# Expert layers of a mixture-of-experts tower by pairs of tiles: first layer with the weights stationary, its result transposed as it is made

## The chip, the cores and the metric

The program runs on one core of one Trainium2 chip. The time is what the device takes for one execution, in microseconds (us). The core has a matrix engine (TensorE, PE in the profile; its weight loads are PEld), a vector engine (VectorE, DVE), an activation engine (ScalarE, ACT), a general one (GpSimd, POOL) and an engine that only issues transfers (SyncE, SP). They run beside each other and meet in semaphores.

## The reference, cut to what matters

1,024 tokens of 256 features come out of a patch embedding and a gated scan over 16 positions. What the change touches is the last layer, a mixture of four experts of which each token uses the two with the highest router probability:

```python
rh = gelu(x @ rW1 + rb1)                      # exact gelu, no approximation
probs = softmax(rh @ rW2 + rb2)
weights, indices = top_k(probs, 2)
for e in range(4):
    xi = x * token_mask[..., e:e + 1]
    h = gelu(xi @ We1[e] + be1[e])            # 256 -> 1024
    yo = h @ We2[e] + be2[e]                  # 1024 -> 256
    out = out + yo * combine_w[..., e:e + 1]
return residual + out
```

The router sees all tokens before their experts are known. An expert computes its own tokens only.

## The kernel before, in words

**Tiles.** Token and expert pairs (2,048 of them) are sorted by expert into 19 tiles of 128 rows, each of one expert. As the rows are only known at run time, the kernel works out tables: for each tile its expert (`e_of_tile`), the 128 rows to fetch (`gather_idx`), where to add them (`scatter_idx`) and their weights (`slot_w`). The first `NA` = 5 tiles come from the first half of the tokens alone (`first_positions`, `first_slots`, `first_tiles`, L777 to L830), so that they can start early. The other 14 come from a second table, worked out on VectorE between the steps of the first tiles: `second_weights` (L832), `second_starts` (L843), `second_positions` (L857), `second_slots` (L875), `second_lanes` (L901), `second_map` (L907) and `second_tiles` (L914). In these, `then` (L579) is a wait for the instruction just issued.

**Precision.** Every product is made of three: each operand is split into a high part, rounded to fp32r, and the rest. `three` (L1020 to L1022) issues high x high, high x low and low x high. ScalarE writes the high part and VectorE subtracts it to get the low one (`lo_part`, L591).

**One tile, in steps.** `gather` (L343, GpSimd) fetches 128 rows of the normalised input into `xg`. `turn_in` (L1250, TensorE) transposes them (two transposes) into bank 3; `xg_high` (ScalarE, L386) and `xg_low` (VectorE, L591) split them. `up_proj` (TensorE) makes the first layer: the tile's input is stationary, 512 columns of the expert's weights move, twelve matmuls in banks 4 and 5. `evacuate` (VectorE, L948) adds the bias, a row for all 128 lanes, into `hpre`. `turn` (TensorE, L1278) transposes `hpre` by eight transposes into banks 6 and 7. `gelu` (ScalarE, L538 and L539) is applied to them twice, once into `hT_raw` and once, rounded, into `hT_hi`; `split` (VectorE) makes `hT_lo`. `down_proj` (TensorE) makes the second layer: 24 matmuls, with `hT` stationary and 256 columns of weights moving. `result` (VectorE, L968) adds the second bias, `weigh` (ScalarE, L546) multiplies by the weights of the rows, and an indirect transfer that adds in memory (`scatter`, L377, GpSimd) writes them out.

**Order.** TensorE's order is written out by hand and software-pipelined over three tiles: first layer of tile i, input transposes of i+1, transposes of i-1, second layer of i-2. Steps 0 to 3 are written out with the second table between them, steps 4 to 17 are a loop over two tiles on TensorE, VectorE and ScalarE, and the last three are written out again. The expert's number is a register, loaded from `e_of_tile` before the steps that use it (`value_load`), and addresses the weights.

```python
for i in range(4):
    up_proj(i, i % 2, i == 0)
    ...
with pe.Fori(FULL.start // 2, FULL.stop // 2) as m:
    for par in range(2):
        i = 2 * m + par
        up_proj(i, par, False)
        turn_in(i + 1, 1 - par, m + 1 + par)
        turn(i - 1, 1 - par, False)
        down_proj(i - 2, par, False)
```

**GpSimd's queue.** Gathers run up to five tiles ahead of the scatters, in one queue. A scatter waits for the one before it to have landed (`scattered`), so that no two add to the same row at once. `y_w` has two buffers, so `weigh(j)` waits until scatter j-2 has landed.

Of the kernel before, what the change touches and what calls it, by code (L numbers as in the profile page):

```python
# [21 lines left out]
NA = -(-(TOPK * HT - E * (P - 1)) // P)  # L22
NAP = NA + NA % 2
NT = NA + (TOPK * TOKENS - NA * P + E * (P - 1)) // P
TILE_BITS = P.bit_length() - 1
# [12 lines left out]
C_COLS = C_NEGHALF + G  # L38
# [6 lines left out]
def tower(nc, xT, w1, w2, b2, bw, cw, gw, gb, rw1, rb2, we1, be1, we2, be2, vecs, consts, out):  # L45
# [77 lines left out]
    unused = place("unused", [8], 207.5)  # L123

# [12 lines left out]
    def row(at, *specs):  # L137
# [18 lines left out]
    (full, ntile, taken, left, start, shiftb, fix, base, reach, e_f, fixed, pos, selpos, isb, isa, psum2, pos2, w2s,  # L156
     slot_no, hi2, lo2, oh_hi, tab, padz) = row(
        RT, ("full", [E, G], f32), ("ntile", [E], f32), ("taken", [E], f32), ("left", [E], f32), ("start", [E], f32),
        ("shiftb", [E], f32), ("fix", [E], f32), ("base", [E], f32), ("reach", [NTP, E - 1], f32), ("e_f", [NTP], f32),
        ("fixed", [E, GH], f32), ("pos", [2, E, GH], f32), ("selpos", [2, E, GH], f32), ("isb", [2, E, GH], f32),  # L160
# [15 lines left out]
    xg = place("xg", [2, D], 203.75)  # L176

# [40 lines left out]
    y_ok, yw_ok, scattered = sem("y_ok"), sem("yw_ok"), sem("scattered")  # L218
    dve_step = sem("dve_step")
# [17 lines left out]
    FULL = range(4, 18)  # L237

    with nc.Block() as block:

        @block.sync
        def _(sp):
# [27 lines left out]
            for k in range(2):  # L270
# [5 lines left out]
                if k == 0:  # L276
                    sp.wait_ge(proj_done, G)
                    sp.dma_start(be1_bc[:, :, :], be1.partition_broadcast(P)).then_inc(be_in, 16)

        @block.gpsimd  # L280
        def _(pool):
# [61 lines left out]
            def gather(j):  # L343
                if j >= NT:
                    return
                if j >= 2:
                    pool.wait_ge(gathered[j % 2], 16 * (j // 2))
                    pool.wait_ge(xgT_done, j - 1)
                nc.gpsimd.indirect_dma_start(  # L349
                    out=xg[:, j % 2, :], out_offset=None, in_=xn_rows[:, :],  # L350
                    in_offset=bass.IndirectOffsetOnAxis(ap=gather_idx[:, j:j + 1], axis=0),
                ).then_inc(gathered[j % 2], 16)

# [11 lines left out]
            gather(4)  # L365
# [6 lines left out]
            for j in range(NT):  # L372
                gather(j + 5)
                if j >= 1:
                    pool.wait_ge(scattered, 16 * j)
                pool.wait_ge(yw_ok, j + 1)
# [991 lines left out]
```

## Time and profile before

| | |
|---|---|
| median of 3 runs | 222.13 us (221.07 to 222.20) |
| the profiled execution's own time | 223.08 us |
| its span in the profile | 221.3 us |
| granted clock of TensorE, mean | 0.97 |
| TensorE busy | 204.7 us (93%), 1,234 matmuls |
| VectorE busy | 131.2 us (59%) |
| ScalarE busy | 110.8 us (50%) |
| GpSimd busy | 91.5 us (41%) |

The own time of the profiled execution holds its span and 1.8 us around it. Busy time is the union of an engine's instructions. Matmuls overlap in the records: one is listed with 0.28 or 0.39 us, while the next starts 0.12 or 0.23 us after it. For TensorE the distance from start to start is therefore what an instruction costs, and the same holds, to a lesser degree, for ScalarE and VectorE. A wait is listed as idle time before an instruction, with what ended it.

### The profile page before, as it was taken

The page shows a single profiled execution, that of the slowest core. Times are in us where ns is not written, and L with a number is a line of the kernel's source. Part 1 is how long each engine was busy: PE and PEld are TensorE (multiplying, and loading weights), DVE is VectorE, ACT ScalarE, POOL GpSimd, SP SyncE. Part 2 cuts the span into 40 slices and gives each one's busy share as a digit, 9 for nine tenths or more (in the row PEclk, how much of TensorE's full clock was granted, in tenths as well). Part 3 has the DMA queues.
Part 4 walks back from the last instruction along what each step waited for, and adds up shares of the span by engine and source line. Part 5 has one row for each costly group of instructions (what it writes and reads, how often), then busy time and mean ns, then how long its engine had stood idle before and what let it go on. Part 6 is the DMA issues. An engine that isn't in the chain of part 4 may idle for free.

```text
span 221.3 us, 4441 instructions
## 1 busy us (share of the span) xinstructions
PE 204.7 (93%) x1234; PEld 176.1 (80%) x1237; DVE 131.2 (59%) x317; ACT 110.8 (50%) x200; POOL 91.5 (41%) x94
## 2 busy tenths in 40 slices
PE   7899999899989999989999999999999999999900
PEld 2578776786868887868999999999999999999900
DVE  1678986689556788885654555554555555455300
ACT  4678667988592454405454345453344543354500
POOL 0000999999820720506544223443324442112340
PEclk9999999999967999999999999999999999999995
DMA  5999970999997110001531122221223211222222
GB/s 174 330 345 357 417 277 1 320 349 353 341 242 128 47 53 0 0 27 29 78 48 26 35 47 47 47 27 24 44 47 47 47 21 26 24 24 28 24 24 24
DMA packets 16940, 25.18 MB, mean 114 GB/s; under 512 B 1601, under 2 KB 13121, under 8 KB 16801
## 3 DMA queue, kind: packets, MB, share of 16 engines
q1 hardware_dynamic: 12080, 18.99, 24.8%
q0 software_dynamic: 4704, 6.03, 17.4%
q8 instruction: 6, 0.10, 0.2%
q14 instruction: 6, 0.04, 0.1%
q10 hardware_dynamic: 144, 0.01, 0.1%
HBM read 20.31 MB, written 4.72 MB: 113 GB/s over the span
## 4 chain that ended last, share of the span: by engine, by line
PE 70%; DMA 7%; issue 6%; DVE 5%; ACT 5%; POOL 3%; SPq 1%; POOLq 0%; DVEq 0%
PE bank L1020 15%; PE bank L1022 15%; PE bank L1021 15%; PE bank L1278 6%; DMA out_rows<-y_w,scatter_idx 3%; PE bank L1164 2%; DMA xg<-xn_rows,gather_idx 2%; ACT xn L439 2%; DMA w_raw<-in_w 2%; PE bank L1250 2%; PE bank L1165 2%; PE bank L1137 2%; PE bank L1047 2%; PE bank L1168 2%; PE bank L1080 2%
## 5 line engine op out<-in xcount | busy, mean ns | idle before, releaser
L377 POOL DMA_INDIRECT out_rows<-y_w,scatter_idx x19 | 30.3, 1594 | 66.3 <-ACT y_w L546 59.9
L1020 PE MATMUL bank<-w2e_hi,hT_hi 128*128 x152 | 44.5, 293 | 0.1
L1022 PE MATMUL bank<-w2e_hi,hT_lo 128*128 x152 | 43.0, 283 | 0.0
L1021 PE MATMUL bank<-w2e_lo,hT_hi 128*128 x152 | 43.0, 283 | 0.0
L948 DVE TENSOR_TENSOR hpre<-bank,be_bc 128x512 f32<-128x512 f32 x38 | 26.1, 691 | 27.4 <-PE bank L1022 25.9
L591 DVE TENSOR_TENSOR hT_lo<-hT_raw,hT_hi 128x512 fp32r<-128x512 f32 x38 | 26.1, 692 | 16.4 <-ACT hT_hi L539 16.4
L1020 PE MATMUL bank<-w1e_hi,xg_hi 128*128 x76 | 30.4, 400 | 0.5 <-DVE xg_lo L591 0.5
L1021 PE MATMUL bank<-w1e_lo,xg_hi 128*128 x76 | 29.8, 392 | 0.0
L1022 PE MATMUL bank<-w1e_hi,xg_lo 128*128 x76 | 29.7, 391 | 0.0
L1020 PEld LDWEIGHTS bank<-w2e_hi,hT_hi 128*128 128x128 f32 x152 | 29.1, 192 | 0.2 <-issue 0.2
L1021 PEld LDWEIGHTS bank<-w2e_lo,hT_hi 128*128 128x128 f32 x152 | 29.2, 192 | 0.0
L349 POOL DMA_INDIRECT xg<-xn_rows,gather_idx x19 | 20.3, 1068 | 21.4 <-DVE scatter_idx L921 7.5
L1022 PEld LDWEIGHTS bank<-w2e_hi,hT_lo 128*128 128x128 f32 x152 | 29.1, 191 | 0.0
L546 ACT ACTIVATE y_w<-y,slot_w 128x256 f32<-128x256 f32 x19 | 9.7, 511 | 37.1 <-DVE y L968 34.4
L386 ACT ACTIVATE xg_hi<-bank 128x256 fp32r<-128x256 f32 x19 | 7.3, 384 | 36.0 <-PE bank L1250 36.0
L538 ACT ACTIVATE hT_raw<-bank 128x512 f32<-128x512 f32 x38 | 22.8, 600 | 3.3 <-PE bank L1278 1.9
L539 ACT ACTIVATE hT_hi<-bank 128x512 fp32r<-128x512 f32 x38 | 22.9, 603 | 0.0
L293 POOL TENSOR_TENSOR w1e_lo<-w1e_raw,w1e_hi 128x256 fp32r<-128x256 f32 x32 | 22.8, 748 | 0.0
L1278 PE MATMUL bank<-cst,hpre 128*128 128x128 f32 x152 | 19.7, 272 | 0.0
L1020 PEld LDWEIGHTS bank<-w1e_hi,xg_hi 128*128 128x128 f32 x76 | 14.3, 188 | 3.8 <-issue 1.3
L1278 PEld LDWEIGHTS bank<-cst,hpre 128*128 128x128 f32 x152 | 17.2, 140 | 0.1
L1022 PEld LDWEIGHTS bank<-w1e_hi,xg_lo 128*128 128x128 f32 x76 | 14.3, 188 | 3.2
(196 smaller groups left out, 356.3 us busy)
## 6 DMA issues: line engine op xcount, KB each, us to landing
w1e_raw<-in_we SPq DMA_DIRECT2D x4, 1024.0 KB, 12.2
w2e_raw<-in_we SPq DMA_DIRECT2D x4, 1024.0 KB, 9.4
x_raw<-in_xT SPq DMA_DIRECT2D x12, 256.0 KB, 5.2
be_bc<-in_be SPq DMA_DIRECT2D x1, 2048.0 KB, 8.5
out_rows<-h SPq DMA_DIRECT2D x2, 512.0 KB, 6.8
xn_rows<-xn SPq DMA_DIRECT2D x2, 512.0 KB, 7.3
w2e_lo<-in_we POOLq DMA_DIRECT2D x2, 512.0 KB, 6.9
w_raw<-in_w SPq DMA_DIRECT2D x6, 128.0 KB, 4.5
```

The source lines that it names most:

```text
L293: ins = nc.gpsimd.tensor_tensor(w1e_lo[:, e, c, s], w1e_raw[:, e, c, s], bf(w1e_hi[:, e, c, s]), ALU.subtract)
L349: nc.gpsimd.indirect_dma_start(out=xg[:, j % 2, :], out_offset=None, in_=xn_rows[:, :], in_offset=bass.IndirectOffsetOnAxis(ap=gather_idx[ ...
L377: nc.gpsimd.indirect_dma_start(out=out[:, :], out_offset=bass.IndirectOffsetOnAxis(ap=scatter_idx[:, j:j + 1], axis=0), in_=y_w[:, j % 2, ...
L538: nc.scalar.activation(hT_raw[:, par, 4 * n:4 * n + 4], src, ACT.Gelu)
L539: nc.scalar.activation(hT_hi[:, par, 4 * n:4 * n + 4], src, ACT.Gelu).then_inc(gelu_ok, 1)
L546: nc.scalar.activation(y_w[:, par, :], y[:, par, :], ACT.Copy, scale=slot_w[:, bass.ds(j, 1)]).then_inc(yw_ok, 1)
L591: V.tensor_tensor(dst, src, bf(hi), ALU.subtract).then_inc(done, 1)
L948: V.tensor_tensor(hpre[:, par, n * 512:(n + 1) * 512], bank[4 + n][:, :], be1_bc[:, bass.ds(e, 1), n * 512:(n + 1) * 512].squeeze(1), ALU. ...
L1020: T.matmul(dst, st_hi, mv_hi, start=first, stop=False)
L1021: T.matmul(dst, st_hi, mv_lo, start=False, stop=False)
L1022: return T.matmul(dst, st_lo, mv_hi, start=False, stop=last)
L1278: ins = T.transpose(bank[6 + n][:, rows(c)], hpre[:, par, hc * P:(hc + 1) * P], ident)
```

## The change

Of the 19 tiles, the first `NA` = 4 (5 before) and the last `NS` = 3 still go singly, and the twelve between them go as six pairs of tiles of one expert each. The tables are laid out for that: each expert's tiles after the first ones are counted, as many as possible are put in pair slots, and the rest in single slots or pair slots that stay over. `second_starts` has 20 vector instructions for that (6 before), `second_positions` 10 (9 before), `second_map` one more, `second_weights` two more.

A pair's first layer is turned round. The weights are the stationary operand and the inputs of both tiles, 256 columns, move, so that the result comes out transposed in banks 4 to 7, and `evacuate` and `turn` are not used for it. The expert's weights of the first layer are copied from their place by expert to a fixed one, `w1s_hi` by ScalarE and `w1s_lo` by VectorE, in four quarters each. The bias is a column for each 128 hidden features (`be1_cols`, a new transfer on SP's queue), added by the activation. Gelu is applied in pieces of 256 columns: eight into `pT_raw` and eight into `pT_hi` for a pair. `pT` and `w1s` have one buffer each, the gathered inputs `xp` two.

The loops are gone: all steps are written out. The hand-written orders of all engines change, GpSimd's too: gathers of tiles 4 and 5 now stand behind the second table.

```diff
-NA = -(-(TOPK * HT - E * (P - 1)) // P)
+NA = 4
+NS = 3
+NPAIR = (NT - NA - NS) // 2
+FIRST_S = NA + 2 * NPAIR
...
+    xp = place("xp", [2, 2, D], 160.75)
+    xp_hi = place("xp_hi", [DC, 2 * P], 164.75, f32r)
+    xp_lo = place("xp_lo", [DC, 2 * P], 166.75, f32r)
+    w1s_hi = place("w1s_hi", [DC, HID], 179.75, f32r)
+    w1s_lo = place("w1s_lo", [DC, HID], 152.75, f32r)
+    pT_hi = place("pT_hi", [HC, 2 * P], 187.75, f32r)
...
+                    sp.dma_start(be1_cols[:, :, :], be1c.rearrange("p (e c) -> p e c", e=E)).then_inc(cols_in, 16)
```

GpSimd's order:

```diff
+            gather(0)
...
+            gather(3)
...
+            pool.wait_ge(idx_ok, 3)
+            pool.wait_ge(xn_stored[1], 16)
+            gather(NA)
+            gather(NA + 1)
...
+            scatter(0)
+            gather(NA + 2)
+            gather(NA + 3)
+            for j in range(1, NA):
+                scatter(j)
+            for m in range(NPAIR):
+                for j in (NA + 2 * m, NA + 2 * m + 1):
+                    if j + 4 < NT:
+                        gather(j + 4)
+                scatter(NA + 2 * m)
+                scatter(NA + 2 * m + 1)
+            for j in range(FIRST_S, NT):
+                scatter(j)
```

ScalarE's new steps and order:

```diff
+            def pair_rows(m):
+
+                e = act.value_load(e_of_tile[0:1, NA + 2 * m:NA + 2 * m + 1], min_val=0, max_val=E - 1)
+                for b in range(4):
+                    act.wait_ge(pair_up, 4 * m + b + 1)
+                    if b == 0:
+                        act.wait_ge(down_done, NA + 2 * m)
+                    for dst in (pT_raw, pT_hi):
+                        for c in range(2):
+                            ins = nc.scalar.activation(dst[:, 2 * b + c, :], bank[4 + b][:, c * 2 * P:(c + 1) * 2 * P], ACT.Gelu,
+                                                       bias=be1_cols[:, bass.ds(e, 1), 2 * b + c:2 * b + c + 1].squeeze(1))
+                    ins.then_inc(pair_gelu, 1)
...
+                for b in range(4):
+                    if m >= 1:
+                        act.wait_ge(pair_up, 4 * (m - 1) + b + 1)
+                    q = slice(b * 2 * P, (b + 1) * 2 * P)
+                    hi_part(w1s_hi[:, :, q], bf(w1e_hi[:, bass.ds(e, 1), :, q].squeeze(1)), w1s_hi_ok)
...
+            gelu(2)
             act.wait_ge(idx_ok, 2)
+            weigh(0)
+            weigh(1)
+            gelu(3)
+            act.wait_ge(emap_ok, 1)
+            chosen_high(0)
+            xp_high(0)
+            weigh(2)
+            act.wait_ge(cols_in, 16)
+            for m in range(NPAIR):
+                pair_rows(m)
+                if m + 1 < NPAIR:
+                    xp_high(m + 1)
+                    chosen_high(m + 1)
+                if m == 0:
+                    weigh(NA - 1)
+                if m + 1 < NPAIR:
+                    weigh(NA + 2 * m)
+                    weigh(NA + 2 * m + 1)
```

VectorE's new steps and order:

```diff
+            def chosen_low(m):
...
+                    V.tensor_copy(w1s_lo[:, :, q], bf(w1e_lo[:, bass.ds(e, 1), :, q].squeeze(1))).then_inc(w1s_lo_ok, 1)
...
+            def pair_split(m):
+                for b in range(4):
+                    dve.wait_ge(pair_gelu, 4 * m + b + 1)
+                    q = slice(2 * b, 2 * b + 2)
+                    lo_part(pT_lo[:, q, :], pT_raw[:, q, :], pT_hi[:, q, :], pair_lo_ok)
...
+            result(0, e0)
+            split(2)
+            e = chosen_low(0)
+            result(1, e1)
+            split(3)
+            result(2, e2)
+            xp_low(0)
+            result(3, e3)
+            for m in range(NPAIR):
+                pair_split(m)
+                if m + 1 < NPAIR:
+                    xp_low(m + 1)
+                    following = chosen_low(m + 1)
+                    result(NA + 2 * m, e)
+                    result(NA + 2 * m + 1, e)
+                    e = following
```

TensorE's new steps and order:

```diff
+            def pair_up_proj(m):
+
+                pe.wait_ge(xp_ok, m + 1)
+                for b in range(4):
+                    if m >= 1:
+                        pe.wait_ge(pair_gelu, 4 * (m - 1) + b + 1)
...
+                    pe.wait_ge(w1s_hi_ok, 4 * m + b + 1)
+                    pe.wait_ge(w1s_lo_ok, 4 * m + b + 1)
+                    for hc in (2 * b, 2 * b + 1):
+                        dst = bank[4 + b][:, hc % 2 * 2 * P:(hc % 2 + 1) * 2 * P]
+                        for c in range(DC):
+                            hs = slice(hc * P, (hc + 1) * P)
+                            ins = three(dst, w1s_hi[:, c, hs], w1s_lo[:, c, hs], xp_hi[:, c, :], xp_lo[:, c, :], c == 0, c == DC - 1)
+                    ins.then_inc(pair_up, 1)
+
+            def pair_down_proj(m, side):
...
+                for hc in range(HC):
+                    if side == 0 and hc % 2 == 0:
+                        pe.wait_ge(pair_lo_ok, 4 * m + hc // 2 + 1)
...
+            down_proj(0)
+            up_proj(3)
+            turn(2)
+            second_table()
+            down_proj(1)
+            turn(3)
+            down_proj(2)
+            pair_in(0)
+            down_proj(3)
             pe.wait_ge(emap_ok, 1)
+            for m in range(NPAIR):
+                pair_up_proj(m)
+                if m + 1 < NPAIR:
+                    pair_in(m + 1)
+                    pair_down_proj(m, 0)
+                    pair_down_proj(m, 1)
+            turn_in(NA)
+            pair_down_proj(NPAIR - 1, 0)
+            up_proj(NA)
+            turn_in(NA + 1)
+            pair_down_proj(NPAIR - 1, 1)
+            up_proj(NA + 1)
+            turn_in(NA + 2)
+            turn(NA)
+            up_proj(NA + 2)
+            turn(NA + 1)
+            down_proj(NA)
+            turn(NA + 2)
+            down_proj(NA + 1)
+            down_proj(NA + 2)
```

## Rows read from the trace of the kernel before

**Rows 1.** The page's first part: busy time, share of the span, instructions.

```profile
PE 204.7 (93%) x1234; PEld 176.1 (80%) x1237; DVE 131.2 (59%) x317; ACT 110.8 (50%) x200; POOL 91.5 (41%) x94
```

**Rows 2.** Timeline of PE, one loop step: start us, duration us, engine, line, operation.

```profile
123.32 0.40 PE L1020 MATMUL bank<-w1e_hi,xg_hi 128*128 x1
...
126.07 0.38 PE L1250 MATMUL bank<-cst,xg 128*128 128x128 f32 x2
126.29 1.04 PE L1278 MATMUL bank<-cst,hpre 128*128 128x128 f32 x8
127.08 0.36 PE L1020 MATMUL bank<-w2e_hi,hT_hi 128*128 x1
127.28 0.28 PE L1021 MATMUL bank<-w2e_lo,hT_hi 128*128 x1
...
130.04 0.40 PE L1020 MATMUL bank<-w1e_hi,xg_hi 128*128 x1
```

**Rows 3.** Timeline of PE around the second table, and at the end.

```profile
85.51 0.49 PE L1020 MATMUL bank<-w1e_hi,xg_hi 128*128 x1 [0.22 <-DVE xg_lo L591]
...
96.88 0.44 PE L1250 MATMUL bank<-cst,xg 128*128 128x128 f32 x2 [1.07 <-DMA xg<-xn_rows,gather_idx]
...
97.95 1.95 PE L1239 MATMUL bank<-tab_rhs,oh_lo 128*128 128x60 f32 x16
...
203.74 1.04 PE L1278 MATMUL bank<-cst,hpre 128*128 128x128 f32 x8
```

**Rows 4.** Timeline of POOL at the end, and the page's issues (us to landing last).

```profile
205.78 1.55 POOL L377 DMA_INDIRECT out_rows<-y_w,scatter_idx  x1 [4.78 <-ACT y_w L546]
...
213.76 1.55 POOL L377 DMA_INDIRECT out_rows<-y_w,scatter_idx  x1 [2.47 <-DMA out_rows<-y_w,scatter_idx]
xg<-xn_rows,gather_idx POOLq DMA_INDIRECT x19, 2.8
```

**Rows 5.** Timeline of ACT: instructions of the kinds that the change adds.

```profile
18.54 1.67 ACT L386 ACTIVATE x_hi<-x_raw 128x512 fp32r<-128x512 f32 x3
...
47.09 0.69 ACT L454 ACTIVATE rh<-bank,vec 128x512 f32<-128x512 f32 x1 [0.60 <-PE bank L1168]
47.68 2.00 ACT L386 ACTIVATE w2e_hi<-w2e_raw 128x1024 fp32r<-128x1024 f32 x2
...
126.49 0.39 ACT L386 ACTIVATE xg_hi<-bank 128x256 fp32r<-128x256 f32 x1 [1.63 <-PE bank L1250]
...
194.62 0.59 ACT L539 ACTIVATE hT_hi<-bank 128x512 fp32r<-128x512 f32 x1
...
204.51 0.51 ACT L546 ACTIVATE y_w<-y,slot_w 128x256 f32<-128x256 f32 x1 [1.81 <-DVE y L968]
```

**Rows 6.** Timeline of DVE: small instructions, a register load (90.21 to 91.03), and hand-offs.

```profile
15.93 0.29 DVE L679 TENSOR_SCALAR power_cols<-powers 128x256 f32<-128x256 f32 x1
...
84.34 0.69 DVE L948 TENSOR_TENSOR hpre<-bank,be_bc 128x512 f32<-128x512 f32 x1 [0.61 <-PE bank L1022]
...
88.50 0.17 DVE L885 TENSOR_SCALAR slot_no<-pos 128x16 int32<-128x16 f32 x1
88.70 0.17 DVE L887 TENSOR_SCALAR hi<-slot_no 128x16 int32<-128x16 int32 x1
88.78 0.17 DVE L888 TENSOR_SCALAR lo<-slot_no 128x16 int32<-128x16 int32 x1
...
90.21 0.18 DVE L899 TENSOR_TENSOR vals<-w2s,vals 128x16 f32<-128x16 f32 x1
91.03 1.29 DVE L948 TENSOR_TENSOR hpre<-bank,be_bc 128x512 f32<-128x512 f32 x2 [0.64 <-issue]
...
126.47 0.69 DVE L948 TENSOR_TENSOR hpre<-bank,be_bc 128x512 f32<-128x512 f32 x1 [0.67 <-PE bank L1022]
...
195.24 0.69 DVE L591 TENSOR_TENSOR hT_lo<-hT_raw,hT_hi 128x512 fp32r<-128x512 f32 x1 [0.55 <-ACT hT_hi L539]
```

**Rows 7.** A window of 20 us: length, busy us of each engine, granted clock, DMA share, GB/s.

```profile
60.00:80.00 20.00, 19.00 (x99) 15.97 (x101) 13.18 (x58) 12.10 (x20) 7.17 (x5) 0.83 0.60 132
```

More of the change, by code:

```diff
@@ L123, in tower @@
     unused = place("unused", [8], 207.5)
+    be1_cols = place("be1_cols", [E, HC], 207.25)
     CH = 168.75
@@ L543, in weigh @@
+            def weigh(j):
                 act.wait_ge(y_ok, j + 1)
[L544 removed]
+                if j >= 2:
                     act.wait_ge(scattered, 16 * (j - 1))
[L546 to L553 removed]
+                nc.scalar.activation(y_w[:, j % 2, :], y[:, j % 2, :], ACT.Copy, scale=slot_w[:, j:j + 1]).then_inc(yw_ok, 1)
@@ L843, in second_starts @@
             def second_starts():
                 dve.wait_ge(counts_done, 1)
-                total = bank[2][:, E:2 * E]
-                then(V.tensor_tensor(full[:, :, :], up(total, G), lead(cst[:, C_THR8:C_THR8 + G], E), ALU.is_gt))
+                low, total = bank[2][:, 0:E], bank[2][:, E:2 * E]
+                V.tensor_tensor(full[:, :, :], up(total, G), lead(cst[:, C_THR8:C_THR8 + G], E), ALU.is_gt)
+                then(V.tensor_tensor(base[:, :], low, count_a[:, :], ALU.add))
+                V.tensor_tensor(rank_b[:, :, :], incl[:, 1], up(base[:, :], GH), ALU.add)
@@ new lines, in second_starts @@
+                V.scalar_tensor_tensor(either[:, :], pairs, NPAIR + NA / 2, pairs, ALU.max, ALU.add)
+                then(V.scalar_tensor_tensor(shiftb[:, :], pair0[:, 0:E], 2.0, taken[:, :], ALU.mult, ALU.subtract))
+                V.tensor_tensor(single1[:, :], single0[:, :], pairs.broadcast_to([P, E]), ALU.add)
+                V.tensor_tensor(single0[:, :], single0[:, :], either[:, :].broadcast_to([P, E]), ALU.add)
+                V.tensor_tensor(passed[:, :], shiftb[:, :], bound[:, :], ALU.add)
@@ L991, in _ @@
-            xg_low(3, 1)
-            second_lanes(0)
-            second_lanes(1)
-            split(1, 1)
-            result(0, 0, True, e0)
-            second_lanes(2)
-            second_lanes(3)
+            for q in range(4):
+                second_lanes(q)
+            split(1)
+            e3 = expert_of(3)
+            evacuate(3, e3)
             second_map()
-            evacuate(3, 1, False, expert_of(3))
             second_tiles()
-            xg_low(4, 0)
-            split(2, 0)
@@ L1003, in _ @@
-            result(1, 1, True, e1)
-            with dve.Fori(FULL.start, FULL.stop, 2) as i:
-                step(i, 0)
-                step(i + 1, 1)
-            for i in range(FULL.stop, NT + 2):
-                if i < NT:
-                    evacuate(i, i % 2, False, expert_of(i))
-                if i - 1 < NT:
-                    split(i - 1, (i - 1) % 2)
-                result(i - 2, i % 2, False, expert_of(i - 2))
+            result(0, e0)
+            split(2)
+            e = chosen_low(0)
@@ L1014, in _ @@
+            evacuate(NA, e4)
+            xg_low(NA + 1)
+            result(FIRST_S - 1, e)
+            e5 = expert_of(FIRST_S + 1)
+            evacuate(NA + 1, e5)
+            xg_low(NA + 2)
+            split(NA)
+            e6 = expert_of(FIRST_S + 2)
+            evacuate(NA + 2, e6)
+            split(NA + 1)
+            result(FIRST_S, e4)
+            split(NA + 2)
+            result(FIRST_S + 1, e5)
+            result(FIRST_S + 2, e6)
         @block.tensor
@@ L1315, in _ @@
[L1315 to L1328 removed]
+            up_proj(0)
```

356 lines of the change are left out of this document (208 added, 148 removed).

## The prediction, made before the changed kernel was run

> **What bounds the kernel now.** I read the busy shares first, then the order of time of TensorE in the expert part, then the other engines against it, then the end. TensorE is busy 93% of the span [rows 1]. In a steady step of the expert loop its starts follow one another without a gap [rows 2]: twelve first-layer matmuls of 512 columns from 123.32 to 126.07 (2.75 us, 0.229 each), two transposes 0.22, eight transposes 0.79, twenty-four second-layer matmuls of 256 columns from 127.08 to 130.04 (2.96 us: the first 0.20, the others 0.120 each). That is 6.72 us a tile. ScalarE and VectorE wait for TensorE there; only around the tables (85 to 100 us) does TensorE wait, 0.22 us for VectorE and 1.07 us for a gather [rows 3]. After the last tiles a queue of scatters ends the kernel: one every 3.99 us [rows 4], the first of the last three started by the weighting at 204.51 [rows 5] of the tile whose second layer ended at 203.74 [rows 3]. So the time moves with that point of TensorE, tile 16's second layer.
>
> **TensorE's work in a pair.** Two tiles cost 13.44 us before. After: first layer 48 matmuls of 256 columns at 0.120 = 5.76 us (2 x 2.75 = 5.50 before); the sixteen transposes of the hidden rows go (-1.58); four transposes of the inputs stay at 0.11 (0.45); second layer 48 x 0.120 = 5.76; one switch from transposes to matmuls (+0.08) in place of two. Sum 12.05 us, 1.39 less. That is all TensorE can gain, 8.3 us over six pairs. No row has the new form (256 columns with w1s stationary), but the second layer's rows have the same size and type, one load of weights to each matmul; bounds are 0.11 and 0.13 (0.5 us a pair each way).
>
> The rows show that a load and the matmul before it overlap, since 0.120 us holds both. The Trainium skill (TensorE: Matmul & The Clock Gate, Part 3, "What overlaps and what doesn't") says that weight loads overlap matmuls in flight only in other row groups. By it a 128-column load (0.107 by its formula) and 0.109 of streaming would add to 0.216, the pair's first layer would take 10.4 us, and the total would be near 247 us. The trace disagrees at 0.120, so the rule gets under 1 chance in 100.
>
> **What takes its place: ScalarE's activations.** The second layer of a pair now stands right behind its first layer, with no other tile between. It needs gelu (four of 256 columns a bank, sixteen a pair, all with a bias column) and then VectorE's split. A gelu of 512 columns with a bias column starts 0.59 before the next instruction [rows 5]; 256 columns less are 0.21 (0.60 against 0.39), which gives 0.38 each, 1.52 a bank, against TensorE's 1.44. Let T be the start of a pair's first layer. Bank 0's last matmul begins at T+1.32 and lasts 0.28; with 0.23 to the next engine (from the last first-layer matmul, begun 0.229 before 126.07 and 0.40 long, to the evacuation at 126.47 [rows 2, 6]) gelu starts at T+1.83. The result, weighting and register load ahead of it (0.82 from start to start [rows 6]) end at T+1.7, just hidden. The last gelu starts 15 x 0.38 later and lasts 0.48; 0.03 and the split's 0.69 [rows 5, 6] and 0.14 to TensorE follow: T+8.87. TensorE would want that quarter at 5.76+0.45+0.08+18 x 0.12 = T+8.45. So it waits 0.42, and a pair takes 12.47 us. The copies of the next pair's weights lie behind: ScalarE 4 x 0.52 [rows 5] done at T+11, VectorE's four copies at T+10 to 11.4. Their cover is the pair's second half of the second layer; with it gone they would cost 2.1 us a pair. Gathers come two pairs ahead, 2.8 us each [rows 4].
>
> **A stall in pair 1.** On ScalarE the weighting of tile 3 stands behind pair 0's gelus and the copy for pair 1. It starts at T0+10.85; its scatter follows 0.76 after its end (204.51+0.51 to 205.78 [rows 4, 5]), at T0+12.1, and lands at T0+15.8. The weighting of tile 5 waits for that scatter (four must have landed), and pair 1's gelus are queued behind it: they start at T0+16.7 and not at T1+1.83 = T0+14.3. That costs 2.45 us once; pairs 0 and 1 together take 27.4.
>
> **The start.** Only four tiles now stand in the first table, so tile 4's gather waits for the second one, and there is no fifth tile to fill the time. I walk it on the clock of before. VectorE's second_starts has 20 instructions in place of 6, at 0.20 where one waits for the last and 0.09 where not [rows 6]: 2.9 us for 1.2. Of the 1.7, 0.9 was idle time (0.61 of it before the evacuation at 84.34 [rows 6]); the third first layer starts 0.84 late, at 86.35 (85.51 before [rows 3]). From there TensorE runs without a gap: 2.85, 0.22, 0.79, 2.96 (first second layer, to 93.17), 2.75, 0.79, table 2.07 (to 98.78), 2.96, 0.79, 2.96 (to 105.49), transposes 0.45. The waits of 0.3 and 1.07 of before are gone. VectorE, behind its lanes (4 x 0.62), the fourth evacuation (register load 0.82) and a map that is 0.2 longer, sends the scatter indices at 100.1; the two gathers, 1.27 apart, land by 104.5 at 2.8 us each [rows 4], and one microsecond more would still be covered. Then its order is result 0, split 2, weight copies 101.8 to 103.2, result 1; weighting 1 and gelu 3 on ScalarE wait for that: gelus 103.96 to 106.0, splits in time for down 3 (106.05 to 109.0). ScalarE copies pair 0's weights 106.2 to 108.3, then the pair's inputs, and VectorE's low part ends at 109.6: T0 = 109.75, a wait of 0.75. Before, TensorE had as much behind it at 203.74 - 14 x 6.72 = 109.7 (thirteen more tiles, and two first layers with a turn, lie before 203.74). The start thus comes out even: longer chain and lost filler against two waits that go.
> The copies on VectorE are the open price: a one-source SBUF instruction of 256 columns takes 0.29 [rows 6], which makes 0.42 and a pitch of 0.34 for 512; the other end is the 0.60 pitch of the 0.69 us split. I take 0.34, nearest in form; 0.60 makes T0 1.1 later.
>
> **The sum.** T0 109.75; pairs 0 and 1 27.4, to 137.15; three pairs of 12.47, to 174.56. From the last pair's start: second layer of its first tile done at 9.59; 2.75; 0.22; 2.96; 2.75; 0.22+0.79; a wait of 0.48, since the low part of tile 18's input stands behind the evacuation of tile 17; 2.75; 0.79; 2.96: 26.25. Tile 16 is through at 200.8, 2.9 us before 203.74. The three scatters behind it are as before. The profiled execution took 223.1 us (span 221.3), 0.95 over the median of the runs; its 2.9 less makes 222.1 - 2.9 = 219.2 us. Edits at nothing: be1_cols' 16 KB transfer (SP waits for h2 behind it), the changed constants, the removed loops (TensorE shows no gap at a loop's turn).
>
> **The rivals.**
> TensorE stays the only bound in the pairs (hand-offs some 0.4 us shorter than I add up): 6 x 0.42 less, 216.7 us. For it: the margin is only 0.42 in 12. Against: 1.52 a bank is above 1.44 by rows.
> Small prices add up to no change: copies at 0.60 (+1.1) and the gelu's pitch at 0.40 (five pairs x 15 x 0.02 = +1.5): 221.8 us. For it: every hand-off of the chain counts, and none is covered.
> Slower, ScalarE becomes the bound: if activations with a moving bias column don't overlap and follow at their duration of 0.48, each pair's gelus end 1.5 later: 75 x 0.10 = +7.5, 226.7 us. The kernel turns slower from a pitch of 0.38+2.9/75 = 0.42. Against it: the 0.10 of overlap is there in the row with the router's bias. For it: the bias address comes from a register, which no activation in the rows has on its bias.
> The clock: between 60 and 80 us its mean was 0.83 [rows 7], with waits and small matmuls before it fell; at half speed that is 0.17 x 20 / 0.5 = 6.8 us. Pair 1's stall leaves TensorE some 3 us of waits in 6. One such fall costs up to half of 6.8, 3.4 us: 222.6.
>
> **How the numbers follow.** Forecast 0.42, TensorE-bound 0.13, small prices 0.22, ScalarE-bound 0.10, clock 0.08, the rest 0.05 to either side. Half a percent, 1.1 us, is about what a measurement of this kernel tells from no change. Faster: the first, the second and a third of the third, 0.62; same 0.21; slower 0.17. The range goes from 216.5 (the second rival) to 224.5 (clock and small prices together); the forecast's own is 217.6 to 220.9.
>
> **What would show it.** The mean pitch of pT gelus 0.38; TensorE waits of about 0.4 in each pair before the last quarter of down on ACT/DVE; starts of pair first layers 12.5 apart, the second to third near 15, with weighting 5 released by a scatter; pair first layer 5.8 long; T0 near 109.8; VectorE's weight copies 0.42. Wrong if the gelu pitch is over 0.42, if the first pair starts after 112, or if pairs are 13.4 or more apart.

## The result, and the profile after

Measured together on one chip, the changed kernel took 220.68 us (median of 20 runs, 220.07 to 221.73) and the kernel before 222.25 (20 runs, 220.31 to 223.82): a ratio of 0.9944, with a 95% interval of 0.9925 to 0.9963. By the ratio the change makes the kernel faster by 0.56%, some 1.2 us; the two medians are 1.6 apart. The direction was right and the time lies in the range, but the gain is far below the 2.9 us that were forecast.

The page of the changed kernel (span 218.7 us, the execution's own time 220.51), its first part and the groups of the second layers of the pairs, of the new first layers and of the gelus; the last column is the idle time before a group and what ended most of it, where "issue" is time in which the engine waited for nothing that the profile shows:

```profile
PE 199.7 (91%) x1282; PEld 175.2 (80%) x1284; DVE 124.4 (57%) x328; ACT 132.0 (60%) x266; POOL 94.7 (43%) x94
...
L1173 PE MATMUL bank<-w2e_hi,pT_hi 128*128 x96 | 29.0, 302 | 2.5 <-DVE pT_lo L687 1.5
L1175 PE MATMUL bank<-xp_hi,w1s_lo 128*128 128x256 f32 x96 | 27.2, 283 | 0.0
...
L610 ACT ACTIVATE pT_raw<-bank,be_cols 128x256 f32<-128x256 f32 x48 | 20.9, 503 | 4.8 <-PE bank L1175 4.6
L1173 PEld LDWEIGHTS bank<-w2e_hi,pT_hi 128*128 128x128 f32 x96 | 18.3, 190 | 5.1 <-issue 5.1
```

TensorE is busy for 5.0 us less than before and ScalarE for 21.2 us more (110.8 before [rows 1]). TensorE's share fell only from 93% to 91%, so it is still the bound; but its 2.5 us of idle time ahead of the first matmul of a group of second-layer matmuls is new, and 1.0 us of it has no releaser that is an engine. Those are the places to look at.

TensorE in the expert part (in brackets the idle time before an instruction and what ended it): the third first layer; the inputs of the first pair and the second layer of tile 3; the first pair's start, its second layer with the last quarter, six matmuls, of its first tile (118.28) and the second tile's (119.43); the next pair; the end of tile 16's second layer:

```profile
85.40 0.49 PE L1173 MATMUL bank<-w1e_hi,xg_hi 128*128 x1 [0.69 <-DVE xg_lo L687]
...
104.57 0.38 PE L1469 MATMUL bank<-cst,xp 128*128 128x128 f32 x2
105.74 0.44 PE L1469 MATMUL bank<-cst,xp 128*128 128x128 f32 x2 [0.79 <-DMA xp<-xn_rows,gather_idx]
106.76 0.38 PE L1173 MATMUL bank<-w2e_hi,hT_hi 128*128 x1 [0.58 <-issue]
...
109.73 0.28 PE L1173 MATMUL bank<-xp_hi,w1s_hi 128*128 128x256 f32 x1
...
115.49 0.60 PE L1469 MATMUL bank<-cst,xp 128*128 128x128 f32 x4
115.84 0.36 PE L1173 MATMUL bank<-w2e_hi,pT_hi 128*128 x1
...
117.95 0.28 PE L1175 MATMUL bank<-w2e_hi,pT_lo 128*128 x1
118.28 0.38 PE L1173 MATMUL bank<-w2e_hi,pT_hi 128*128 x1
118.50 0.28 PE L1174 MATMUL bank<-w2e_lo,pT_hi 128*128 x1
...
118.97 0.28 PE L1175 MATMUL bank<-w2e_hi,pT_lo 128*128 x1
119.43 0.38 PE L1173 MATMUL bank<-w2e_hi,pT_hi 128*128 x1 [0.18 <-issue]
...
122.40 0.28 PE L1173 MATMUL bank<-xp_hi,w1s_hi 128*128 128x256 f32 x1
...
201.29 1.03 PE L1441 MATMUL bank<-cst,hpre 128*128 128x128 f32 x8
```

The pair's first layer is 5.76 us long (109.73 to 115.49), 0.120 a matmul, as the second layer's rows had let expect [rows 2]. The Trainium skill's rule on weight loads (TensorE: Matmul & The Clock Gate, Part 3, "What overlaps and what doesn't") would have made it 10.4 by the prediction's estimate; the trace of the new form disagrees with it as that of the old one did. The last quarter starts at 118.28 in place of 118.07 (117.95+0.12), and its first matmul then takes 0.22 until the next and not 0.12: 0.31 in all. Between the two tiles stands a second gap that no semaphore explains: 119.43 in place of 119.09, and again a first matmul of 0.22 (to 119.65): 0.44.

To compare kernels I use the stretch from the first expert matmul (the matmul of w1e of tile 0, before the first row above) to the end of tile 16's second layer, since what lies before it changes from one execution to the next. Before, it was 203.74 - 77.52 = 126.22 us; after, 201.29 - 76.95 = 124.34. That is 1.88 less, where the forecast had 2.9. Here are the parts of it, with the pairs' starts at 109.73, 122.40, 136.75, 149.41, 162.08 and 174.75:

```
part                                        forecast   trace    difference
first expert matmul to the first pair         32.23    32.78      +0.55
pairs 0 and 1                                 27.40    27.02      -0.38
pairs 2, 3 and 4                              37.41    38.00      +0.59
last pair to the end of tile 16               26.25    26.54      +0.29
sum                                                               +1.05
```

The scatters behind are as they were (203.32, 207.35 and 211.31, 4.0 apart [rows 4]), and so is the clock: it falls to half for 6.8 us ahead of the expert part, as before [rows 7], and again behind the last matmul, as before; in between it is at full speed.

ScalarE in pair 0 and at the start of pair 1 (109.73 is the pair's start), then VectorE's last split of pair 0, then GpSimd's scatter of tile 3:

```profile
111.47 0.84 ACT L610 ACTIVATE pT_raw<-bank,be_cols 128x256 f32<-128x256 f32 x2 [2.33 <-PE bank L1175]
...
116.51 0.90 ACT L610 ACTIVATE pT_hi<-bank,be_cols 128x256 fp32r<-128x256 f32 x2
117.23 0.68 ACT L438 ACTIVATE xp_hi<-bank 128x512 fp32r<-128x512 f32 x1
117.70 2.28 ACT L438 ACTIVATE w1s_hi<-w1e_hi 128x512 fp32r x4
119.79 1.21 ACT L630 ACTIVATE y_w<-y,slot_w 128x256 f32<-128x256 f32 x2
125.11 0.51 ACT L630 ACTIVATE y_w<-y,slot_w 128x256 f32<-128x256 f32 x1 [4.11 <-DMA out_rows<-y_w,scatter_idx]
125.83 0.84 ACT L610 ACTIVATE pT_raw<-bank,be_cols 128x256 f32<-128x256 f32 x2 [0.21 <-issue]
```

```profile
117.44 0.69 DVE L687 TENSOR_TENSOR pT_lo<-pT_raw,pT_hi 128x512 fp32r<-128x512 f32 x1 [0.76 <-ACT pT_hi L610]
```

```profile
121.13 1.55 POOL L396 DMA_INDIRECT out_rows<-y_w,scatter_idx  x1 [7.23 <-ACT y_w L630]
```

The sixteen gelus take 5.76 us from start to start (111.47 to 117.23), 0.36 each. The weighting of tile 5 waits 4.11 us for the scatter of tile 3, and pair 1's gelus stand behind it: the stall that was forecast, at its place.

### The profile page after: what moved, and what is told of

Same layout as the page of the kernel before. It is cut to its first block, busy times and chain, and to the rows that moved or that the text cites. A ratio compares the mean times of both kernels' runs of the same rounds, so it can differ in the third digit from the quotient of the medians.

```text
span 218.7 us, 4179 instructions
## 1 busy us (share of the span) xinstructions
PE 199.7 (91%) x1282; PEld 175.2 (80%) x1284; DVE 124.4 (57%) x328; ACT 132.0 (60%) x266; POOL 94.7 (43%) x94
## 4 chain that ended last, share of the span: by engine, by line
PE 57%; issue 12%; ACT 9%; DMA 9%; DVE 5%; POOL 4%; SPq 1%; ACTq 0%; DVEq 0%; POOLq 0%
PE bank L1173 14%; PE bank L1175 12%; PE bank L1174 12%; DMA out_rows<-y_w,scatter_idx 5%; ACT pT_raw L610 2%; PE bank L1317 2%; PE bank L1200 2%; ACT xn L491 2%; PE bank L1201 2%; DMA w_raw<-in_w 2%; ACT pT_hi L610 2%; PE bank L1195 2%; DMA xp<-xn_rows,gather_idx 2%; PE bank L1290 2%; PE bank L1318 2%
## 5 line engine op out<-in xcount | busy, mean ns | idle before, releaser
L1173 PE MATMUL bank<-w2e_hi,pT_hi 128*128 x96 | 29.0, 302 | 2.5 <-DVE pT_lo L687 1.5
L1175 PE MATMUL bank<-xp_hi,w1s_lo 128*128 128x256 f32 x96 | 27.2, 283 | 0.0
L1174 PE MATMUL bank<-xp_lo,w1s_hi 128*128 128x256 f32 x96 | 27.2, 283 | 0.0
L1173 PE MATMUL bank<-xp_hi,w1s_hi 128*128 128x256 f32 x96 | 27.2, 283 | 0.0
L1174 PE MATMUL bank<-w2e_lo,pT_hi 128*128 x96 | 27.1, 282 | 0.0
L1175 PE MATMUL bank<-w2e_hi,pT_lo 128*128 x96 | 27.1, 282 | 0.0
L610 ACT ACTIVATE pT_raw<-bank,be_cols 128x256 f32<-128x256 f32 x48 | 20.9, 503 | 4.8 <-PE bank L1175 4.6
L610 ACT ACTIVATE pT_hi<-bank,be_cols 128x256 fp32r<-128x256 f32 x48 | 21.0, 513 | 0.0
L1173 PE MATMUL bank<-w2e_hi,hT_hi 128*128 x56 | 16.4, 292 | 0.7 <-issue 0.6
L1175 PE MATMUL bank<-w2e_hi,hT_lo 128*128 x56 | 15.8, 283 | 0.0
```

The costliest lines, as they stand in the source:

```text
L610: ins = nc.scalar.activation(dst[:, 2 * b + c, :], bank[4 + b][:, c * 2 * P:(c + 1) * 2 * P], ACT.Gelu, bias=be1_cols[:, bass.ds(e, 1), 2 ...
L1173: T.matmul(dst, st_hi, mv_hi, start=first, stop=False)
L1174: T.matmul(dst, st_hi, mv_lo, start=False, stop=False)
L1175: return T.matmul(dst, st_lo, mv_hi, start=False, stop=last)
```

## The experiments

Each experiment is read in two ways: by the ratio of its runs to those of the kernel before on the same chip, and by its expert part as defined above, in one trace. The letters are those of the expectations: L the register load of the expert's number on TensorE's queue, S the stall of pair 1 behind tile 3's weighting.

**The changed kernel again**, unedited, as the base of the others.

> The changed kernel again, as the base for the other three. In its first trace the part from the first expert matmul (76.95) to the end of tile 16's second layer (201.29) is 124.3 us against 126.2 before, 1.9 less where I had summed 2.9. Theory L (register loads): what is missing is mostly the load of the expert's number on TensorE's queue, exposed wherever a wait stands right ahead of it: some 0.33 in each pair and 0.6 at the second layer of tile 3. Rival F (the front): the pairs gain as summed and the kernel loses elsewhere, ahead of the expert layers; then the first expert matmul starts later here than in the kernel before, by 0.5 us or more in both traces. L expects it within 0.6 us of 77.0 and the pair starts 12.67 apart, as in the first trace; the time 0.994 of before.

221.23 us median (12 runs), ratio 0.995 (0.9925 to 0.9975). Expert part 124.37; pairs 12.69, 14.23, 12.69, 12.68, 12.69 apart. Two traces of the changed kernel agree within 0.03 us in the expert part, so differences of a few tenths can be read there that the medians can't show.

**One register load for a pair.** TensorE keeps the expert's number from the first second layer of a pair for the second.

```
-                e = expert_of(NA + 2 * m)
+                if m not in pair_e:
+                    pair_e[m] = expert_of(NA + 2 * m)
+                e = pair_e[m]
```

> TensorE loads a pair's expert once; the second tile's second layer uses the same register. Theory L: the gap between the two second layers (0.33 us from start to start beyond the 0.12) goes, pair starts 12.34 apart, 6 x 0.33 = 2.0 us less than the changed kernel. Rival (the gap is the wait for y or the change of bank, or ScalarE's gelus bound the pair anyway): the gap stays or moves to the next pair's last quarter, pair starts 12.6 or more, under 0.5 us gained.

219.58 us (6 runs), ratio 0.9888 (0.9852 to 0.9923). Expert part 122.45, 1.92 less than the base; pairs are 12.25 apart (12.69), 0.44 less each; only pair 1 gains no more than 0.09, since its stall is counted from pair 0's start and takes up what pair 0 has won. TensorE between the two tiles:

```profile
118.77 0.28 PE L1175 MATMUL bank<-w2e_hi,pT_lo 128*128 x1
119.10 0.38 PE L1173 MATMUL bank<-w2e_hi,pT_hi 128*128 x1
119.31 0.28 PE L1174 MATMUL bank<-w2e_lo,pT_hi 128*128 x1
119.43 0.28 PE L1175 MATMUL bank<-w2e_hi,pT_lo 128*128 x1
...
119.79 0.28 PE L1175 MATMUL bank<-w2e_hi,pT_lo 128*128 x1
119.91 0.28 PE L1173 MATMUL bank<-w2e_hi,pT_hi 128*128 x1
```

The wait for the split before the last quarter is still there (119.10 in place of 118.89), and no second one follows. The load was the cause of the second gap.

**Tile 3's weighting early.** ScalarE weighs tile 3 right behind pair 0's gelus, ahead of the next pair's inputs and weights.

```
                 pair_rows(m)
+                if m == 0:
+                    weigh(NA - 1)
                 if m + 1 < NPAIR:
                     xp_high(m + 1)
                     chosen_high(m + 1)
-                if m == 0:
-                    weigh(NA - 1)
```

> Tile 3's weighting moves ahead of the copy for pair 1 on ScalarE. Theory S (the scatter of tile 3 holds the weighting of tile 5, and with it pair 1's gelus): scatter 3 starts near 118.4 instead of 121.1, lands 2.7 us sooner, pair 1 takes about 12.7 instead of 14.35, 1.65 us less in all. Rival (pair 1 is long since its gathers or its weight copies come late): pair 1 stays over 14 us, with the same quarters waited for.

219.63 us (6 runs), ratio 0.989 (0.9852 to 0.9927). Expert part 122.65, 1.72 less; pair 1 takes 12.67 (14.23), and the other pairs are unchanged. ScalarE ahead of pair 1's gelus:

```profile
123.81 0.51 ACT L630 ACTIVATE y_w<-y,slot_w 128x256 f32<-128x256 f32 x1 [1.29 <-DVE y L1086]
124.89 0.84 ACT L610 ACTIVATE pT_raw<-bank,be_cols 128x256 f32<-128x256 f32 x2 [0.57 <-PE bank L1175]
```

The weighting of tile 5 no longer waits for a DMA, and the gelus wait for TensorE. The stall is one chain, and its price was its whole excess over a plain pair.

**Both tiles' second layers, a quarter of each in turn.** TensorE does quarter 0 of the first tile, quarter 0 of the second, and so on, in pairs 0 to 4, with one register load. When the last split comes, TensorE then has 1.44 us of second layer left and not 0.72+2.88.

```
+                for q in range(4):
+                    pe.wait_ge(pair_lo_ok, 4 * m + q + 1)
+                    for side in range(2):
+                        for hc in (2 * q, 2 * q + 1):
...
-                    pair_down_proj(m, 0)
-                    pair_down_proj(m, 1)
+                    pair_down_both(m)
```

> For pairs 0 to 4 TensorE takes the second layers of both tiles quarter by quarter, one after the other, so that the last quarter is wanted 2.16 us later; one register load. Theory G (the wait before the last quarter, 0.31 us a pair, is for the chain of gelus and splits only): both the wait and the 0.33 of the register go, pair starts 12.05 apart, 5 x 0.62 = 3.1 us less than the changed kernel. Rival (ScalarE is the bound with its 16 gelus, copies and weightings, or the weightings at the pair's end now come together and delay the next gelus): starts 12.4 or more apart.

216.94 us (6 runs), ratio 0.977 (0.9736 to 0.9805). Expert part 119.57, 4.80 less, more than the 3.1 expected. Pairs are 11.95, 12.44, 11.96, 11.95 and 11.95 apart: four times 0.73 for the wait and the load together (0.31+0.44), and 1.79 in pair 1. There the gelus still start late, 4.05 us after the pair's start (126.03 - 121.98; 3.43 in the base kernel's first trace), but behind the last split only a quarter of each tile is left (1.44 us in place of 3.60), so most of the stall's price goes too. I had counted the stall as untouched. What TensorE waits for in pairs and tail (109 to 200 us), each line with the us in total, the number of waits and the longest:

```profile
PE bank L1173 <- DVE pT_lo L687: 0.5, 2, 0.3
PE bank L1173 <- issue: 0.3, 1, 0.3
PE bank L1173 <- DVE xg_lo L687: 0.2, 1, 0.2
```

With 11.95 a pair stands at TensorE's own work: the 12.05 of the forecast was 0.10 too much.

**The kernel before, once more**, to see whether its front differs from the changed kernel's.

> The kernel before again, one look. The expert part of the changed kernel (first expert matmul to the end of tile 16's second layer) was 124.34 and 124.37 us in its two traces, 1.9 less than the 126.22 of before, while the times differ by 1.2 (0.995). Rival F, a longer front in the changed kernel: here the first expert matmul comes before 76.9, and the expert part stays at 126.2. If it is the luck of single executions: it comes between 77 and 78, as in the two traces of the changed kernel (76.95, 77.42). The expert part tells whether 126.22 repeats.

Own time 223.96, span 222.1, first expert matmul 78.18, expert part 126.29 (126.22). The front differs within one and the same kernel: the clock's fall ahead of the expert part lasted 6.8 us in one trace of the kernel before and 10.2 in the other, and 6.8 and 10.2 in the two of the changed kernel, whose first expert matmuls lie at 76.95 and 77.42. The front says nothing of the change. Here is the gather that TensorE waits for in the kernel before, first its issue on GpSimd and then the wait:

```profile
93.21 0.98 POOL L349 DMA_INDIRECT xg<-xn_rows,gather_idx  x1
```

```profile
97.60 0.44 PE L1250 MATMUL bank<-cst,xg 128*128 128x128 f32 x2 [1.17 <-DMA xg<-xn_rows,gather_idx]
```

From 93.21 to 97.60 are 4.4 us, where the median landing is 2.8 [rows 4]. The same gather took 4.3 in the trace on record (92.58 to 96.88).

**VectorE's copies last.** The copies of pair 0's weights go behind tile 1's result and tile 3's split.

```
             split(2)
-            e = chosen_low(0)
             result(1, e1)
             split(3)
+            e = chosen_low(0)
```

> VectorE's order around the first pair: result of tile 1 first and the weight copies of pair 0 behind the split of tile 3, where before the copies stood at the time of the two gathers. Theory P (the copies hold back GpSimd's gather of tile 5: 1.21 us on the queue instead of 0.98, and a late landing that TensorE waits 0.8 for; then the register load of tile 3's second layer lies open, 0.6): the gather takes 0.98 and lands within 3.0, the input transposes of pair 0 don't wait, the first pair starts 31.8 after the first expert matmul instead of 32.8, 1.0 us less in all. Rival (the gather is late for itself, as its queue was cold, or the copies are then the last thing that pair 0 waits for): the wait stays, the start within 0.3 of 32.8.

221.03 us (12 runs), ratio 0.9935 (0.9913 to 0.9958). The first pair begins 32.49 us after the first expert matmul (32.80 in the base, 31.8 expected of the theory): 0.3 of a hoped 1.0. Expert part 123.98. In the changed kernel the second gather's issue stands beside those copies, here it doesn't; GpSimd and VectorE of the changed kernel, then GpSimd and TensorE of this one:

```profile
101.92 1.21 POOL L387 DMA_INDIRECT xp<-xn_rows,gather_idx  x1 [0.30 <-issue]
```

```profile
101.89 1.48 DVE L1101 CAST w1s_lo<-w1e_lo 128x512 fp32r x4
```

```profile
102.22 0.96 POOL L387 DMA_INDIRECT xp<-xn_rows,gather_idx  x1 [0.30 <-issue]
```

```profile
105.80 0.44 PE L1469 MATMUL bank<-cst,xp 128*128 128x128 f32 x2 [0.55 <-DMA xp<-xn_rows,gather_idx]
106.75 0.38 PE L1173 MATMUL bank<-w2e_hi,hT_hi 128*128 x1 [0.51 <-issue]
```

The gather's issue took 1.21 (once 1.20) in all seven traces that have the copies beside it and 0.96 in the three that don't, but it is late without them too: 3.6 us from 102.22 to 105.80. So the wait is mostly the gather's own, and the rival was nearer.

**No copies after the first pair.** The copies of weights for pairs 1 to 5 are left out, so that these pairs use the first pair's first-layer weights and the output differs.

> Leaves out the copies of the weights to the fixed place on ScalarE and VectorE for pairs 1 to 5 (they use pair 0's weights in the first layer); everything else stays. Prediction's theory (copies are covered): pair starts stay 12.6 to 12.7 apart and pair 1 stays over 14. Rival (they cost time, through the queue of ScalarE or by shutting GpSimd out): pair starts 12.4 or less, or pair 1 shorter by over 0.5.

One execution: own time 220.99, expert part 122.96. Pairs 12.66, 12.80, 12.69, 12.69 and 12.69 apart: the copies cost nothing in a plain pair, as forecast, but without them pair 1's stall is gone as well, which was the sign of the rival. ScalarE's copy of 2.1 us ahead of tile 3's weighting was a link of that chain. The weighting of tile 5 still waits for the scatter, but is done in time:

```profile
124.09 0.51 ACT L628 ACTIVATE y_w<-y,slot_w 128x256 f32<-128x256 f32 x1 [3.14 <-DMA out_rows<-y_w,scatter_idx]
```

**The four edits together** (quarters in turn, one register load, tile 3's weighting early, copies last).

> Interleaved quarters with one register load, tile 3's weighting ahead of pair 1's copy, and the copies of pair 0 last, together. If the three savings are independent of each other: pair starts 11.95 apart, pair 1 as well (12.44 with the interleaving alone), the first pair 1.0 sooner: 1.5 us less than the interleaved kernel's 216.9, near 215.4, faster than the kernel before by 3%. If the start is held by something else (the gather's landing), only 0.5 less.

215.69 us (6 runs), ratio 0.9709 (0.9679 to 0.974). Expert part 118.95; pairs 11.96, 11.95, 11.95, 11.95, 11.95. What is left between first expert matmul and the end of tile 16 is at the start (32.63) and in the tail.

**The start.** TensorE loads the expert's number for tile 3's second layer ahead of the first pair's transposes, and ScalarE evacuates these ahead of its copies.

```
+            e3 = expert_of(tile_of(3))
             pair_in(0)
-            down_proj(3)
+            down_proj(3, e3)
...
-            chosen_high(0)
             xp_high(0)
+            chosen_high(0)
```

> The changed kernel with two edits at the start of the expert part: TensorE loads the expert number of the second layer of tile 3 ahead of the transposes of the first pair's inputs, and ScalarE evacuates those transposes ahead of its four copies of pair 0's weights. In the changed kernel TensorE waited 0.79 us for the gather at the second tile's transposes and then 0.58 us more that no semaphore explains, and the first pair's first layer began 32.78 us after the first expert matmul. Theory L (the 0.58 is the register load, dispatched only after the wait, as the 0.33 between the two second layers of a pair is): the 0.58 falls under 0.15, the 0.79 stays, and the first pair begins 32.2 to 32.4 after the first expert matmul; nothing else moves (pairs 12.67, 14.3, 12.67 apart), so the expert part falls by 0.4 to 0.6 us, the time by 0.2 to 0.3%. Rival (the 0.58 is what TensorE needs to take up matmuls of another form after an idle stretch, or the tile's own split): it stays, and the first pair still begins 32.8 after. ScalarE's copies then end about 0.5 later than before, at 108.9 on the changed kernel's clock, before TensorE is through with the tile at 109.2; if they are late instead, the first pair begins with a wait for ScalarE.

220.32 us (10 runs), ratio 0.9924 (0.9881 to 0.9967). Expert part 123.78, 0.56 less than in the first trace of the changed kernel; the first pair begins 32.26 after the first expert matmul. TensorE:

```profile
105.83 0.44 PE L1470 MATMUL bank<-cst,xp 128*128 128x128 f32 x2 [0.78 <-DMA xp<-xn_rows,gather_idx]
106.27 0.38 PE L1173 MATMUL bank<-w2e_hi,hT_hi 128*128 x1
106.48 0.28 PE L1174 MATMUL bank<-w2e_lo,hT_hi 128*128 x1
```

The wait for the gather stays at 0.78; the 0.58 behind it is gone. The second layer starts as the transposes end. The gain is seen in the traces alone: the interval of the ratio holds that of the changed kernel.

**All of it**, with the register load of the first single tile's first layer moved ahead of the last pair's second layer as well.

> All of the edits together: second layers of a pair quarter by quarter with one register load, the weighting of tile 3 early, VectorE's copies of pair 0 last, the two edits of the start, and the register load of the first single tile's first layer ahead of the last pair's second layer (a wait of 0.26 us of the same kind stands there). The version without the last two parts had its expert part at 118.95 us and its median at 215.7. Theory L: the start gives 0.4 to 0.5 and the single tile's load 0.2, so 118.3 and a median near 215.1, 3.2% under the kernel before. Rival: the two waits are not the loads, and it stays at 118.9 and 215.7. The pairs stay 11.95 apart in either case, since TensorE has no wait left in them.

214.93 us (4 runs), ratio 0.9701 (0.9609 to 0.9793): the least median of all, 3.0% under the kernel before, though its interval holds that of the version without the edits of the start and of the tail. The trace tells them apart: expert part 117.59 against 118.95, of which 0.86 is at the start (31.77 against 32.63) and 0.49 in the tail. L had 0.4 to 0.5 for the start: the gap behind the gather was 0.41 in the trace of the four edits; the wait for the gather is 0.29 shorter besides, which is not the load's doing. All that TensorE waits for from 100 to 205 us:

```profile
PE bank L1471 <- DMA xp<-xn_rows,gather_idx: 0.5, 1, 0.5
PE bank L1173 <- DVE pT_lo L687: 0.3, 1, 0.3
PE bank L1173 <- DVE xg_lo L687: 0.2, 1, 0.2
```

The waits on "issue" are gone, which L asked for. Of the 0.49 in the tail, 0.42 lies at the moved load: the first layer of the single tile begins 0.81 us after the last quarter's first matmul, before 1.23. The last quarter and that first layer, with the four edits:

```profile
177.78 0.38 PE L1173 MATMUL bank<-w2e_hi,pT_hi 128*128 x1 [0.27 <-DVE pT_lo L687]
...
179.01 0.49 PE L1173 MATMUL bank<-w1e_hi,xg_hi 128*128 x1 [0.26 <-issue]
```

and with all of it:

```profile
177.92 0.38 PE L1173 MATMUL bank<-w2e_hi,pT_hi 128*128 x1 [0.27 <-DVE pT_lo L687]
...
178.73 0.39 PE L1173 MATMUL bank<-w1e_hi,xg_hi 128*128 x1
```

## Why the prediction was right, and where it wasn't

**The step that failed: TensorE's register loads at nothing.** "TensorE's work in a pair" lists matmuls, transposes and one switch, and "the sum" sets the rest at nothing since "TensorE shows no gap at a loop's turn". Each second layer also loads its expert's number on TensorE's own queue. Rows 2 show no gap for such loads in the old loop. In a pair the second tile's load stands six matmuls, 0.8 us, behind the wait for the last split, at the start right behind the wait for a gather, and in the tail six matmuls behind a wait again. In these places it costs 0.44, 0.58 and 0.42 us (by the traces without it; the gap at the start lay between 0.41 and 0.59 in eight traces); in the others no gap shows. My reading is that the queue has then no work in store under which a load could go; the runs show the cost and the places, the mechanism is inferred. The load on VectorE had stood in the prediction with 0.82 [rows 6], and the same question was not put to TensorE. Left out were 1.9 us in the pairs, by the run with one load, 0.58 at the start and 0.42 in the tail: 2.9 us. The differences of the other terms, below, bring it down to the +1.05 of the table.

**TensorE's work and the wait for ScalarE were right in kind.** 11.95 us a pair in place of 12.05; the gelu's pitch 0.36 in place of 0.38, which put the last split's end at 118.13, T+8.40, and the wait at 0.31 in place of 0.42. These two give 0.21 a pair back. Together with the load the sum is 11.95+0.31+0.44 = 12.70, and the trace has 12.67.

**The stall of pair 1 was right.** Forecast from T0: scatter 12.1, weighting of tile 5 before 16, gelus 16.7; trace 11.4, 15.4 and 16.1. Pairs 0 and 1 took 27.0 against 27.4, since the gelus are faster and the stall takes up pair 0's load. Moving the weighting, or leaving the copies out, made it vanish.

**The copies were covered**, with VectorE's pitch of 0.35 (four in 1.48) against the 0.34 taken; the other end, 0.60, is refuted. They were however part of the stall's chain.

**The start was right by accident within 0.55.** The third first layer was 0.46 late, not 0.84 (85.40 - 76.95 against 85.51 - 77.52), and the second table took 1.78, not 2.07. Against that, the gather for the pair's second tile landed 3.8 us after its issue began (101.92 to 105.7), not 2.8. I took the median over the gathers where the nearest one, the one that TensorE waits for beside the table [rows 3], was among the slow ones (4.3 from issue to use), and of the nine gathers of that trace whose landing is on record three took 3.5 to 3.7. I wrote that a microsecond more would be covered; it was not, since the issue was late too: 25.0 us after the first expert matmul, where the forecast had 24.2 at most (104.5 - 2.8 - 77.52). The wait of 0.75 for the low part that I had forecast did not come: what came were 0.79 for the gather and 0.58 for the load.

**The tail** was 0.29 longer. The last pair's last quarter began at T+8.55, 0.32 before the forecast's 8.87; from it to tile 16's first layer were 1.23 us and not 0.72 (the load's 0.42 and the slower first matmul). The forecast's wait before tile 18's first layer came at its size (1.47 us from the transposes, 1.49 forecast).

**From the parts to the time.** The expert part gained 1.88 us, the time 1.2 by the ratio (by its interval 0.8 to 1.7) and 1.6 by the medians. The other versions show the same sign: 3.8 against 2.5 with one load, 7.3 against 6.5 with the four edits. The two profiled executions of the kernel before lay 0.8 and 1.4 us above the medians beside them, those of the changed one 0.2 on either side. I had noted the 0.95 of the first and assumed that it would cancel. The mean granted clocks of the runs tell something of it. The 20 runs of the changed kernel are two groups of ten: 0.967 to 0.969 with a median of 220.5 us, and 0.962 or 0.963 with 221.2; its traced executions with the fall of 6.8 and 10.2 us had 0.968 and 0.961. Of the 17 runs of the kernel before beside the version with the four edits, six had 0.965 to 0.967 and took 221.4 to 221.6 us, the eleven others 222.4 to 223.3. Both traced executions of the kernel before (0.972 and 0.959) are like the eleven, and none like the six was traced. What differs in those stays open, and with it why the time gained less than the expert part.

**The rivals.** TensorE as the only bound in the pairs (216.7): against it the wait of 0.31; it came true only with quarters in turn. Small prices adding up (221.8) was nearest to the time (220.7), with other prices than its own: the gelu's pitch was below what I took, and the copies' 0.01 above it. ScalarE as the bound: the pitch of 0.36 is clear of the 0.42 where it decides. The clock: no fall within the expert part in any trace.

## What to carry to other kernels

Write each queue's scalar work (register loads, branches) into the sum, and ask for each load what lies between it and the last wait on its engine: with 0.8 us of queued work or less it cost 0.4 to 0.6 us in this kernel, with several microseconds no gap was seen. Load such values ahead of the wait, and once. When a change closes a slack chain (here gelu to second layer of the same pair), look first for an order that gives the consumer more work per piece of the producer: taking the quarters of the two tiles in turn brought more than the change itself.

## What was not expected of the hardware

A load of an address register on TensorE's queue shows no gap or costs 0.42 to 0.58 us, by whether a wait ended shortly before it; the profile names it only as "issue" and shows but a part of it (0.18 of the 0.44 in a pair), since after a pause the first matmul takes 0.22 us until the next, not 0.12.

A gather's issue on GpSimd took 1.21 us beside VectorE's four copies and 0.96 without them. The Trainium skill (SBUF — State Buffer, "SBUF: two separate sides") says that GpSimd can't write the descriptors of a DMA while VectorE does such a copy, and gives a DMA of 0.62 us that took 3.1. The trace agrees in the direction; the price here was 0.25 us. The copies are not all of it, though: the next gather's issue, at 105.37 with VectorE's splits and no copy beside it, took 1.42 us. No run tells why.

The same gather, 128 rows into one tile, took between 2.7 us and 4.4 us from the start of its issue to its landing or first use (median 2.8 in the profile's page of before). The late ones aren't only those beside the second table: 3.7 us for the one issued at 74.24 and 3.6 at 120.74 in the kernel before, 4.0 at 107.09 in the changed one. No run shows the cause.

The clock's fall ahead of the expert part lasted 6.8 or 10.2 us in different executions of the same kernel (half of full clock, read in rows of one microsecond).
